# An eight-core convolution, attention and expert kernel: new order of the first loads, two convolution banks, new places, ten unread products

## The edit

Rows of the first quarter are loaded and split before any weights; the load of weights beyond the first chunk waits for the second row block, and the chunks are cut anew. The four quarters use two banks in turn (CV and O). The steps of the first chain and the maxima are placed over all 196 taps instead of over the last 98. The load that clears sorted_rows is issued after the late weights instead of before the first stack. TensorE begins with ten products of a buffer of ones, which nothing reads, paced by the rows' first parts. The tables of places, AHEAD and GROUPS have new numbers.

```diff
-GROUPS = ((0, 4), (4, 3), (7, 3), (10, 3))
+GROUPS = ((0, 2), (2, 4), (6, 4), (10, 3))
...
-W_CHUNKS = ((0, 8), (8, 16), (16, 24), (24, 32), (32, 40), (40, TAPS))
+W_CHUNKS = ((0, 4), (4, 12), (12, 20), (20, 30), (30, 40), (40, TAPS))
 BIG_TAPS = 40
+WARM = (1, 3, 4, 2)
...
-FIRST_AT = {"mean.0": 4, "mean.1": 5, "var.0": 11, "var.1": 12, "q.0": 18, "qp.0": 19, "k.0": 20, "kp.0": 21, "v.0": 22,
-            "q.1": 23, "qp.1": 24, "k.1": 25, "kp.1": 26, "v.1": 27}
-MAX0_AT, MAX0_TAPS = 52, 38
-ROWS_AFTER = 6
+FIRST_AT = {"mean.0": 49, "var.0": 54, "q.0": 64, "qp.0": 65, "k.0": 70, "kp.0": 68, "v.0": 65, "mean.1": 103, "var.1": 108,
+            "q.1": 113, "qp.1": 116, "k.1": 129, "kp.1": 129, "v.1": 129}
+CONSTS_AT = 54
+MAX0_AT, MAX0_TAPS = 149, 41
+ROWS_AFTER = 9
...
-AHEAD = (0, 0, 0, 0, 0, 0, 2, 0)
+AHEAD = (0, 0, 1, 0, 0, 0, 1, 0)
...
 # of PE_AT (the tables of the other engines change in the same manner)
-     "tokens.0": (5, 1), "tokens.1": (8, 0), "gate": (8, 1), "rank": (12, 1), "move.0": (18, 0), "move.1": (20, 0),
-     "move.2": (20, 1), "move.3": (21, 1), "resid.0": (0, 1), "resid.1": (2, 1)},
+     "tokens.0": (6, 1), "tokens.1": (8, 0), "gate": (9, 1), "rank": (12, 1), "move.0": (18, 1), "move.1": (20, 1),
+     "move.2": (20, 1), "move.3": (22, 0), "resid.0": (1, 0), "resid.1": (2, 0)},
...
-     "tokens.0": (5, 1), "tokens.1": (6, 0), "gate": (8, 1), "rank": (9, 0), "move.0": (11, 1), "move.1": (14, 1),
-     "move.2": (17, 0), "move.3": (20, 0), "resid.0": (-10, 0), "resid.1": (-9, 1)},
+     "tokens.0": (5, 1), "tokens.1": (6, 0), "gate": (7, 0), "rank": (8, 0), "move.0": (11, 0), "move.1": (11, 0),
+     "move.2": (14, 1), "move.3": (19, 0), "resid.0": (-9, 0), "resid.1": (-8, 0)},
...
-            use(f"conv{i}.{half}", "CV")
-    for t in range(2 * TAPS):
+            use(f"conv{i}.{half}", ("CV", "O")[half])
+    for t in range(2 * B * TAPS):
...
             load_rows(0, 0, 0)
             load_rows(0, 0, 1)
+            load_rows(0, 0, 2)
             load_weights(0)
-            load_rows(0, 0, 2)
+            sp.wait_ge(raw_in[1], 16)
             for c in range(1, len(W_CHUNKS)):
+                if c == 2:
+                    sp.wait_ge(w_in[0], 16)
                 load_weights(c)
             for name in LOADS:
                 sp.dma_start(K[name][:], consts[name]).then_inc(consts_loaded, 16)
             for m, hf in ((0, 1), (1, 0), (1, 1)):
                 for c in range(CH):
                     load_rows(m, hf, c)
-            for i in range(B):
-                sp.dma_start(sorted_rows[i][:, :], consts["empty"][i]).then_inc(emptied, 16)
-                sp.dma_start(ids[:, i, :], consts["ids"][:, i, :]).then_inc(ids_in, 16)
             stack_heads(sp, 0, 0)
             for u in range(0, UNITS - 2, 2):
                 stack_heads(sp, *unit_stacked(u))
                 load_late(LATE_EXPERTS[u // 2])
+            for i in range(B):
+                sp.dma_start(sorted_rows[i][:, :], consts["empty"][i]).then_inc(emptied, 16)
+                sp.dma_start(ids[:, i, :], consts["ids"][:, i, :]).then_inc(ids_in, 16)
...
+            def warm_up():
+
+                pe.wait_ge(warm_ready, 1)
+                for chunk, count in enumerate(WARM):
+                    if chunk:
+                        pe.wait_ge(x_high, chunk)
+                    for _ in range(count):
+                        mm(half("conv0.1"), sq[:, 0:C], sq[:, 0:HL])
+
+            warm_up()
             pe.wait_ge(cleared, CLEARED)
-            for hf in range(2):
-                for tap in range(TAPS):
-                    conv_tap(0, hf, tap)
-            pe.wait_ge(consts_loaded, ALL_CONSTS)
-            for t in range(2 * TAPS):
-                conv_tap(1, t // TAPS, t % TAPS)
+            for t in range(2 * B * TAPS):
+                conv_tap(t // (2 * TAPS), t // TAPS % 2, t % TAPS)
+                if t == CONSTS_AT:
+                    pe.wait_ge(consts_loaded, ALL_CONSTS)
                 for step, hf in first_chain(t):
...
+            nc.vector.memset(sq[:, 0:HL], 1.0).then_inc(warm_ready, 1)
             dve.wait_ge(cleared, X_CLEARED)
-            split_rows(0, 0, 0)
-            split_rows(0, 0, 1)
-            split_weights(0)
-            split_rows(0, 0, 2)
-            for c in range(1, len(W_CHUNKS)):
+            for c in range(CH):
+                split_rows(0, 0, c)
+            for c in range(len(W_CHUNKS)):
                 split_weights(c)
             dve.wait_ge(cleared, CLEARED)
             dve.wait_ge(consts_loaded, ALL_CONSTS)
-            for m, hf in ((0, 1), (1, 0)):
-                for c in range(CH):
-                    split_rows(m, hf, c)
+            for c in range(CH):
+                split_rows(0, 1, c)
             centre(0, 0, 0)
-            centre(0, 0, 1)
             for c in range(CH):
-                split_rows(1, 1, c)
+                split_rows(1, 0, c)
             for hf in range(2):
+                if hf:
+                    centre(0, 0, 1)
+                    for c in range(CH):
+                        split_rows(1, 1, c)
                 for name in PIECES:
```

More of the change, by code:

```diff
@@ L114, in first_max, with heads_table @@
     return range(lo * MAXIMA // MAX0_TAPS, hi * MAXIMA // MAX0_TAPS)
-AHEAD = (0, 0, 0, 0, 0, 0, 2, 0)
+AHEAD = (0, 0, 1, 0, 0, 0, 1, 0)
 MAX_STEPS = ((0, 10), (1, 9))
+def heads_table():
+    ends = {HEAD_MAXIMA * (j + 1) - 1: j for j in range(GH)}
+    table = {}
+    for t in range(2 * B * TAPS):
+        for n in first_max(t):
+            if n in ends:
+                table.setdefault(min(t + ROWS_AFTER, 2 * B * TAPS), []).append(ends[n])
+    return table
+FIRST_HEADS = heads_table()
 def first_heads(t):
-    ready = {j: next(tap for tap in range(2 * TAPS) if HEAD_MAXIMA * (j + 1) - 1 in first_max(tap)) + ROWS_AFTER for j in range(GH)}
-    return [j for j in range(GH) if min(ready[j], 2 * TAPS) == t]
+    return FIRST_HEADS.get(t, [])
 def next_max(u, s):
@@ L193 @@
     {"centre.0": (0, 0), "centre.1": (1, 0), "q.0": (3, 1), "qp.0": (4, 0), "k.0": (4, 1), "kp.0": (5, 0),
[7 rows of a table removed]
[7 rows of a table added]
 )
 ACT_AT = (
[10 rows of a table removed]
[10 rows of a table added]
 )
 POOL_AT = (
[L215 to L220, removed]
+    {"normalise.0": (2, 0), "normalise.1": (4, 1), "rest.0": (5, 1), "low.0": (6, 1), "rest.1": (8, 1),
+     "low.1": (10, 0)},
+    {"normalise.0": (-3, 0), "rest.0": (2, 0), "low.0": (5, 1), "normalise.1": (4, 0), "rest.1": (7, 0),
+     "low.1": (7, 1)},
+    {"normalise.0": (1, 1), "normalise.1": (6, 1), "scatter": (17, 1)},
+    {"normalise.0": (-3, 1), "normalise.1": (2, 1), "scatter": (8, 0)},
 )
@@ L284, in slot_uses @@
             use(name)
-    for name in row_uses(0, first_heads(2 * TAPS)):
+    for name in row_uses(0, first_heads(2 * B * TAPS)):
         use(name)
@@ L468, in build @@
         x_high, x_split = sem("x_high"), sem("x_split")
+        warm_ready = sem("warm_ready")
         full = {s: sem(f"{s}_full") for s in BANKS}
@@ L582, in conv_tap @@
                 if tap == TAPS - 1:
-                    last.then_inc(full["CV"], 1)
+                    last.then_inc(full[slot(use)], 1)
             def mean(l, i, hf):
@@ L587, in mean @@
                 if l == 0:
-                    pe.wait_ge(read["CV"], filled(f"conv{i}.{hf}"))
+                    conv = f"conv{i}.{hf}"
+                    pe.wait_ge(read[slot(conv)], filled(conv))
                 else:
@@ L753, in down @@
                 last.then_inc(full[slot(use)], 1)
-            pe.wait_ge(cleared, CLEARED)
-            for hf in range(2):
-                for tap in range(TAPS):
-                    conv_tap(0, hf, tap)
-            pe.wait_ge(consts_loaded, ALL_CONSTS)
-            for t in range(2 * TAPS):
-                conv_tap(1, t // TAPS, t % TAPS)
+            def warm_up():
[6 more added lines that the diff above has]
+            warm_up()
+            pe.wait_ge(cleared, CLEARED)
+            for t in range(2 * B * TAPS):
+                conv_tap(t // (2 * TAPS), t // TAPS % 2, t % TAPS)
+                if t == CONSTS_AT:
+                    pe.wait_ge(consts_loaded, ALL_CONSTS)
                 for step, hf in first_chain(t):
@@ L772, in _ @@
                     max_rows(0, j)
-            for j in first_heads(2 * TAPS):
+            for j in first_heads(2 * B * TAPS):
                 max_rows(0, j)
@@ L831, in evac_conv @@
                 use = f"conv{m}.{hf}"
-                act.wait_ge(full["CV"], filled(use))
-                nc.scalar.activation(hc[m][:, cols(hf)], half(use), ACT.Identity, bias=vec("conv_b")).then_inc(read["CV"], 1)
+                act.wait_ge(full[slot(use)], filled(use))
+                nc.scalar.activation(hc[m][:, cols(hf)], half(use), ACT.Identity, bias=vec("conv_b")).then_inc(read[slot(use)], 1)
             def inverse_deviation(l, i, hf):
@@ L925, in _ @@
```

(15 more changed lines are left out.)

## The computation

```python
# per image, B=16 in all, L=720 positions, C=128 channels
h = unfold(x, 7x7, stride 3, pad 3) @ W.T + b          # (L, 49*128) @ (49*128, 128)
h = h + attention_rope(layernorm(h))                   # 8 heads of 16
n = layernorm(h)
t = layernorm(n + attention(n)) * g + b                # second attention, without rope
probs = softmax(t @ gate_W + gate_b); e, gw = argmax(probs), max(probs)
out = h + gw * (gelu(t @ W1[e] + b1[e]) @ W2[e] + b2[e])   # one of 8 experts for each position
```

## The kernel as it stood

| what | value |
|---|---|
| median of 3 runs | 553.31 us (551.04 to 553.33) |
| profiled execution, its time | 552.92 us |
| its slowest core's span | 551.1 us (all cores 543.3 to 551.1) |
| TensorE busy | 465.6 us, 84% of the span |
| VectorE busy | 325.4 us, 59% |
| ScalarE busy | 277.2 us, 50% |
| GpSimd busy | 139.3 us, 25% |
| mean granted TensorE clock, over the cores | 0.951 to 0.966 |

### Its profile

The page is one execution under the profiler, slowest core; times in us unless marked ns, Lnnn a source line. Parts: engine busy times, 40 slices in busy tenths (PEclk is TensorE's granted clock), DMA queues, the critical chain, the costliest instruction groups (busy, mean ns, idle before and its releaser), DMA issues.

```text
span 551.1 us, 9530 instructions; the slowest of 8 cores (543.3 to 551.1 us)
## 1 busy us (share of the span) xinstructions
PE 465.6 (84%) x3030; PEld 317.5 (58%) x3030; DVE 325.4 (59%) x699; ACT 277.2 (50%) x677; POOL 139.3 (25%) x265
## 2 busy tenths in 40 slices
PE   0799998999998799998999988998979397781993
PEld 0799987988754344454444543443545146781883
DVE  3848046468588388686695874967853014561462
ACT  3100010201366766877777787676756384741452
POOL 3030001401226412235111343122213202444343
PEclk9999999999999999999999999999988697996897
DMA  8965109433000133300333003330000600005210
GB/s 220 290 156 170 52 1 161 134 72 67 9 2 2 24 68 69 120 1 19 71 68 122 2 1 68 72 101 2 1 1 20 144 10 6 18 28 139 48 32 24
DMA packets 22883, 36.01 MB, mean 65 GB/s; under 512 B 6092, under 2 KB 17260, under 8 KB 22738
## 3 DMA queue, kind: packets, MB, share of 16 engines
q1 hardware_dynamic: 21426, 32.31, 23.9%
q0 software_dynamic: 1408, 3.09, 1.9%
HBM read 23.45 MB, written 6.30 MB: 54 GB/s over the span
## 4 chain that ended last, share of the span: by engine, by line
PE 59%; DVE 10%; ACT 10%; issue 8%; DMA 7%; POOL 4%; DVEq 0%; SPq 0%; ACTq 0%; POOLq 0%
PE ring L559 25%; PE CV L559 24%; PE O L559 9%; ACT P L883 4%; DVE rm L1069 4%; DMA parts<-x 2%; POOL sorted_rows L1387 2%; DMA tile_rows<-sorted_rows 2%; DMA raw<-x 1%; DMA sorted_rows<-tok_rows,slots 1%; POOL rmp L1309 1%; ACT stack_second L875 1%; ACT P L912 1%; DVE x_parts L1010 1%; PE CV L725 1%
## 5 line engine op out<-in xcount | busy, mean ns | idle before, releaser
L1069 DVE TENSOR_REDUCE rm<-ring 120x1 f32<-120x360 f32 x384 | 184.1, 525 | 72.9 <-PE ring L559 69.3
L883 ACT ACTIVATE P<-ring 120x360 f32<-120x360 f32 x384 | 154.1, 477 | 60.6 <-PE ring L559 56.8
L559 PE MATMUL CV<-x_parts,wch 128*128 128x360 f32 x392 | 117.0, 366 | 19.5 <-DVE x_parts L1012 17.3
L559 PE MATMUL ring<-stack_second 96*120 96x360 bf16 (+1 forms) x384 | 99.7, 338 | 5.3 <-ACT P L883 3.9
L559 PE MATMUL ring<-big 96*120 96x360 bf16 (+1 forms) x384 | 98.2, 326 | 5.2 <-ACT P L883 2.7
L559 PEld LDWEIGHTS CV<-x_parts,wch 128*128 128x128 f32 x392 | 74.3, 195 | 23.6 <-issue 19.9
L559 PEld LDWEIGHTS ring<-stack_second 96*120 96x120 bf16 (+1 forms) x384 | 48.3, 135 | 56.1 <-issue 31.8
L559 PEld LDWEIGHTS ring<-big 96*120 96x120 bf16 (+1 forms) x384 | 48.8, 132 | 44.0 <-issue 22.3
L559 PE MATMUL CV<-x_parts,wcl 128*128 128x360 f32 x196 | 67.4, 344 | 0.0
L1309 POOL CAST rmp<-rm 120x6 bf16<-120x6 f32 x96 | 20.2, 211 | 152.7 <-DVE rm L1078 119.3
L912 ACT ACTIVATE P<-ring,b 128x120 f32<-128x120 f32 x104 | 29.0, 366 | 35.7 <-PE ring L559 25.9
(11 more groups left out here) (140 smaller groups left out, 470.7 us busy)
## 6 DMA issues: line engine op xcount, KB each, us to landing
raw<-x SPq DMA_DIRECT2D x8, 594.0 KB, 5.4
big<-parts SPq DMA_DIRECT2D x96, 45.0 KB, 2.1
stack_second<-parts SPq DMA_DIRECT2D x96, 45.0 KB, 2.1
w<-c_w SPq DMA_DIRECT2D x16, 256.0 KB, 3.7
sorted_rows<-c_empty SPq DMA_DIRECT2D x2, 1572.2 KB, 19.6
big<-w_conv SPq DMA_DIRECT2D x5, 512.0 KB, 12.5
tile_rows<-sorted_rows SPq DMA_DIRECT2D x6, 362.8 KB, 7.1
raw<-x SPq DMA_DIRECT2D x3, 540.0 KB, 3.7
```

The source lines that it names most:

```text
L559: return nc.tensor.matmul(out_ap, lhsT, rhs, start=start, stop=stop, skip_group_check=True, **kw)
L883: nc.scalar.activation(P[n % NP][:, j % 2, :], half(use)[0:KB, :], ACT.Exp, scale=SCALE).then_inc(read[slot(use)], 1)
L1069: nc.vector.tensor_reduce(rm[u % 2][:, n // 2, n % 2:n % 2 + 1], half(use)[0:KB, :], AX.X, ALU.max).then_inc(read[slot(use)], 1)
```

## On the chip

The edit saved 1.3% of the run time.

The changed kernel took 545.14 us (median of 4 runs, 543.7 to 546.36), the kernel before 552.89 us; the ratio is 0.9865, with a 95% interval from 0.983 to 0.990. In the profiled execution (546.36 us) the slowest core is core 4, with a span of 544.6 us, against 551.1 us before; the mean of the eight spans went from 547.3 to 541.5 us.

A forecast was written before the change was run, and what follows sets the result against it. The prediction took TensorE to bound the kernel up to about 148 us; about -4 us there and -3 in the tail gave 553.3 - 7 = 546 us, range 538.5 to 552.5.

The forecast's parts named there:

- the first term: Convolution stage up to about 148 us: earlier start, later second quarter and removed stalls together save about 4 us.
- The start: First quarter: rows loaded ahead of weights, first tap near 15 us; unread products save about 2; end near 41, not 45.4.
- The wait at tap 49: Second quarter's start: its row split ends near 47.5 us, a new wait of about 6; +1.5 to +2 us here.
- The rest of the convolution: Behind the second quarter's start: gains stay from two banks, the spread chain and the filled stretch 92 to 97 us.
- two waits at the bank: Convolution behind the second quarter's start: using two banks takes away two waits of 0.7 us.
- the spread chain: Convolution near 76 us: spreading the first chain takes away the waits there, about 1.5 us.
- a stall between 92 and 97 us: Convolution stretch with 8 products and clock 0.72: it fills, saving about 3.5 us.
- a clock drop at tap 49: Second quarter's start: perhaps the clock drops with the wait of about 6 us; no separate size given.
- the stall's cause: Stretch 92 to 97 us: moving sorted_rows' clearing store behind the stack ends DVE's 4.06 us wait for rows.
- The late part: Tail: a first group of two tiles and an earlier last-chain gate and rank save 3 us.
- two waits for tile_rows: Tail: TensorE's two stalls total 20.3 us; about 1.5 us should come off each.

The follow-up runs named there:

- the four experiments built on it: Kernel before with all new places (543.88 us), with the gate's exponential moved (552.24), with new groups and moves alone (548.81), with all other new places (547.98).
- the three kernels with the store moved: The changed kernel (545.14 us), the same with the old places and groups (550.31), and with two second-quarter row blocks loaded before the constants (538.42).

## Looking back

### Why the prediction was right in its number and wrong in its parts

The forecast of 546 us, 7 us under the kernel before, met the measured 545.1. Its two terms, 4 us from the convolution and 3 us from the late part, were both wrong and made up for each other, so that the number was luck. (The parts of the first term, a start of the second quarter 1.5 to 2 us later and 6.4 us saved behind it, add up to 4.4 to 4.9 us rather than 4.) The main cause of the outcome is the new places with the new groups: put alone into the kernel before they gave 543.9 us against 552.4, a ratio of 0.984, as much as the whole change. The new first stage, put alone, gave about 2 us (550.3, ratio 0.996), and on top of the new places nothing that could be measured.

**The start: right.** The forecast was a first tap near 15 us and a first quarter that ends near 41, since the rows are split first and the unread products take the slow first pace away. The first tap started at 14.98, 12 products fitted into the next full 2 us where 8 had, and TensorE was at the end of the quarter at 41.1 (47.48 less a wait of 6.4). Before the change the products up to 22.2 us started 0.30 us apart and those behind them 0.17; after it they started 0.17 us apart from the second on.

**The wait at tap 49: right, and it is what eats the start.** The forecast was that the second quarter's rows stay behind weights and constants in the one load queue and that their split ends near 47.5, after a wait of about 6 us. It ended at 47.42, after 6.4 us; over the eight cores the wait ran from 2.9 to 7.2 us. So the gain of the start was paid back entirely: the second quarter started at 47.48 where it had at 46.13. The granted clock, 0.84 from 40 to 45 us, was 0.50 from 45 to 50 and 0.64 to 55, so half of the full rate at first. With the first two of those row blocks loaded ahead of the constants the clock stayed at 1.00 and the kernel took 538.4 us, 6.7 us less than as changed. The Trainium skill (TensorE: Matmul & The Clock Gate, What's actually happening) knows two levels, 1.2 and 2.4 GHz, the lower after idleness; the trace agrees, with 0.50 behind the 6.4 us wait. The Trainium skill also says (DMA: Bandwidth & Descriptors, Anatomy of one DMA — SWDGE (gpsimd) path) that a wait on a semaphore happens on the queue's issuing sequencer and not in the DMA engines. These loads are SyncE's and not GpSimd's; their constants' first issue moved from 6.89 to 12.47 us behind the two new waits, which agrees.

**The rest of the convolution, 6.4 us saved between the start of the second quarter and the last product: the step that failed.** The terms were 1.4 us for two waits at the bank, 1.5 for the spread chain and 3.5 for a stall between 92 and 97 us, and a clock drop at tap 49 was named as possible but got no price. On the slowest core the saving itself was right: that stretch took 101.2 us before, and 94.8 on each core of the changed kernel with the two row blocks loaded first. Two things were wrong. First, the stall was read on the slowest core alone, and the sum took it for all. In the kernel before, cores 0, 2 and 5 have it in full, their last convolution product starting at 145.9, 147.5 and 147.4 us; core 6 has a smaller one (143.7); cores 1, 3, 4 and 7 have none, start it between 141.4 and 142.2 and need 97.3 us for the stretch. This is 92 to 97 us on core 3 of the kernel before (columns: stretch, length, then PE, PEld, DVE, ACT and POOL busy, clock, DMA share, GB/s), with 32 products at full clock where the slowest core had 8:

```profile
92.00:97.00 5.00, 5.00 (x32) 4.77 (x31) 4.69 (x7) 1.16 (x2) 3.12 (x2) 1.00 0.71 161
```

and this the third row block of the last quarter on core 0, which has to wait for its load as the slowest core's does, while core 3's starts at 84.02 without one:

```profile
90.25 1.77 DVE L1010 CAST x_parts<-raw 128x1188 fp32r<-128x1188 f32 x1 [4.16 <-DMA raw<-x]
```

Second, the clock drop has a price. The table has the starts of convolution products, as means over the eight cores, in us:

| kernel | first | second quarter | third | fourth | last product |
|---|---|---|---|---|---|
| before | 16.7 | 45.3 | 71.9 | 108.6 | 144.0 |
| changed | 15.4 | 47.1 | 79.1 | 109.1 | 143.9 |
| changed, two row blocks ahead of the constants | 15.8 | 42.7 | 72.7 | 102.7 | 137.5 |

The second quarter took 32.0 us in the changed kernel and 30.0 where the clock stayed up, while the third and fourth took the same in both; so the drop cost 2.0 us in the mean, and 2.6 on the slowest core. In the mean, then, the second quarter started 1.8 us later, 2.0 went to the clock, and what else was saved on the stretch was 3.9 us instead of 6.4: the last product starts at 143.9 against 144.0. Taken from slowest core to slowest core it is 145.0 against 147.4, and there the first stage saved 2.4 us instead of 4.

What the forecast said of the stall's cause fits the traces. The load of that last row block is issued some 0.4 us ahead of the store that clears sorted_rows in the kernel before and in the four experiments built on it, and took 3.7 to 8.3 us to land on their 40 cores; in the three kernels with the store moved it took 3.6 to 4.0 us on all 24.

**The late part, 1.5 us from each of two waits for tile_rows: the direction was right, the size was not, and one place of it was missed.** The two waits fell from 20.3 us to 12.4 on the slowest cores, and from 21.4 to 10.9 in the mean of the eight. At image 0's first move, a move half a step later, of two tiles instead of four, with the other moves and loads placed to match, alone cut 7.87 us to 3.23 and the kernel by 3.9 us (548.8 against 552.7). The other new places alone gave 4.7 us (548.0): they made the sixth and seventh attention unit shorter, by 3.6 us in the mean of the cores, where the forecast had nothing at all, and left most of the wait (6.9 of 8.7 us in the mean). Together they close nearly all of it: in the mean of the cores TensorE comes to the first move at 428.8 us instead of 425.8, and the rows are there at 430.2 instead of 434.5. At image 1's first move the wait fell by 1.3 us in all (12.43 to 9.49 and 1.68) on the slowest cores, about as forecast, but from the last attention output to the end nothing clear was saved (94.9 us against 95.2).

**What stays open** is which of the other new places shortened the sixth and seventh unit. The most visible wait there, 5.29 us of VectorE for the exponential of image 0's gate, does not do it alone: with that place alone changed the wait was gone, VectorE waited 4.95 us at another instruction right behind, and the kernel took 552.2 us, as before. The share of the ten unread products was not run by itself; in this kernel nothing of the first quarter's gain is left at tap 49.

### What to carry to other kernels

Take a stall for a term of the sum only after reading the same stretch on all cores. Here three of eight cores had it in full and four not at all, and the slowest of them ended only 1.7 us behind the next core (551.1 against 549.4 us), so its own stall of some 4 us could not be worth 4. When an early stage is made faster, look at once for the next input in the same queue, and price the clock behind the new wait too: here the wait was forecast to within half a microsecond on the slowest core, the clock's 2 us were not in the sum, and moving two loads ahead of the constants was worth 6.7 us where the rest of the stage gave 2. In this kernel the stall at an in-order wait closed almost wholly only when the rows came earlier and the place that reads them came later. A wait on an engine that is not the bottleneck may only move when its cause is taken away: 5.29 us at one instruction of VectorE became 4.95 at another.

### What the runs showed of the hardware

Behind the wait of 6.4 us convolution products started 0.30 us apart up to 53.3 us, and 0.17 us apart from 53.6 on, with a granted clock of 0.50 from 45 to 50 us and 0.64 from 50 to 55. All eight cores of the changed kernel show a drop there; with a wait of 1.5 us at most in the same place no core does. The granted clock of 19 to 21 us in the kernel before reads 1.00, while its products start 0.30 us apart as they do at 0.50 later: the first record of the clock in that trace lies at 22.51 us, where the spacing falls to 0.17, so that 1.00 says nothing of the time ahead of it.

That one and the same load lands without a wait on four cores and 4 us too late on three, in the same execution (a wait of 4.06 to 4.22 us before the third row block of the last quarter on cores 0, 2 and 5, 2.61 on core 6, and none on cores 1, 3, 4 and 7), was not expected. All of these cores issue it in the same order, beside the 3.1 MB that clear sorted_rows. In the five kernels that do so the load took 3.7 to 4.3 us on the 13 cores that issued it up to 80.9 us after the start of their span, and 5.5 to 8.3 on the 12 that issued it from 81.8 us on; between these it took anything from 3.7 to 8.3. Why a later issue makes it slow no run here shows.
